# Fused attention and ternary feed-forward on eight cores: another order of the filler groups, and unread products in two waits at the start

**Profile.** One profiled execution on the slowest core, in us unless ns is written; L12 is line 12 of the kernel. 1 busy time (PEld: TensorE's weight loads), 2 busy tenths in 40 slices (PEclk: granted clock), 3 DMA queues, 4 the chain that ended last, 5 costly groups with the idle time before them and its releaser, 6 DMA issues.

```text
span 2074.3 us, 43127 instructions; the slowest of 8 cores (2068.6 to 2074.3 us)
## 1 busy us (share of the span) xinstructions
PE 2029.5 (98%) x17973; PEld 1071.9 (52%) x17984; DVE 793.7 (38%) x995; ACT 1922.1 (93%) x2100; POOL 118.6 (6%) x124
## 2 busy tenths in 40 slices
PE   6999999999999999999999999999999999999998
PEld 2545655565545665444455554455356654444443
DVE  2355455455585555422533321223433222224302
ACT  2999999999999999999999999999999999999620
POOL 1000030000020000010200000011200000001200
PEclk9999999999999999999999999999999999999999
DMA  9643373445655446543411112344211113433277
GB/s 151 180 142 127 120 193 113 138 138 146 197 140 160 147 139 205 177 138 118 102 38 51 47 43 96 104 131 127 43 41 47 57 42 97 134 101 98 86 219 259
DMA packets 146518, 250.56 MB, mean 121 GB/s; under 512 B 51346, under 2 KB 54418, under 8 KB 145428
## 3 DMA queue, kind: packets, MB, share of 16 engines
q1 hardware_dynamic: 140996, 226.82, 35.3%
q0 software_dynamic: 5328, 20.97, 4.9%
HBM read 220.75 MB, written 35.39 MB: 123 GB/s over the span
## 4 chain that ended last, share of the span: by engine, by line
PE 71%; ACT 18%; issue 7%; DMA 2%; DVE 2%; POOL 0%; DVEq 0%; POOLq 0%; ACTq 0%; SPq 0%
PE psO L847 30%; PE psF L717 20%; ACT PT L900 18%; PE psS L825 8%; PE psS L821 7%; PE psS L763 3%; PE psF L763 2%; DMA Wk_sb<-Wk 1%; DMA ring<-wq 1%; DVE rec L1093 0%; PE psS L795 0%; DMA x1T<-x1bf 0%; DVE Q L946 0%; DVE stats L1013 0%; DVE A L1099 0%
## 5 line engine op out<-in xcount | busy, mean ns | idle before, releaser
L900 ACT ACTIVATE PT<-psS 128x1024 bf16<-128x1024 f32 x2048 | 1895.2, 1038 | 36.9 <-PE psS L825 33.8
L847 PE MATMUL psO<-PT,V 64*128 64x512 bf16 x8192 | 1296.9, 376 | 1.3 <-ACT PT L900 0.9
L821 PE MATMUL psS<-Q,K 64*128 64x512 bf16 x2048 | 771.9, 377 | 15.8 <-ACT PT L900 10.9
L825 PE MATMUL psS<-Q,K 64*128 64x512 bf16 x2048 | 771.7, 377 | 0.0
L847 PEld LDWEIGHTS psO<-PT,V 64*128 64x128 bf16 x8192 | 486.8, 94 | 390.4 <-PE psO L847 17.1
L821 PEld LDWEIGHTS psS<-Q,K 64*128 64x128 bf16 x2048 | 191.3, 93 | 193.2 <-ACT PT L900 87.9
L717 PE MATMUL psF<-x1T,ring 64*128 64x512 bf16 x1536 | 281.8, 376 | 0.7 <-DMA x1T<-x1bf 0.6
L717 PE MATMUL psF<-ring,hT 64*128 64x512 bf16 x1536 | 256.2, 376 | 0.5 <-issue 0.5
L825 PEld LDWEIGHTS psS<-Q,K 64*128 64x128 bf16 x2048 | 191.8, 94 | 64.0
L1093 DVE RECIPROCAL rec<-o_sb 64x128 f32<-64x128 f32 x248 | 208.9, 903 | 4.6 <-DVE o_sb L1082 0.5
L988 DVE TENSOR_SCALAR hT<-psF,b1c 128x512 bf16<-128x512 f32 x96 | 67.7, 747 | 298.5 <-PE psF L717 298.5
(11 more groups left out here) (81 smaller groups left out, 802.1 us busy)
## 6 DMA issues: line engine op xcount, KB each, us to landing
ring<-wq SPq DMA_DIRECT2D x200, 512.0 KB, 3.8
Wch<-W SPq DMA_DIRECT2D x128, 512.0 KB, 4.8
wq<-qout SPq DMA_DIRECT2D x64, 256.0 KB, 5.2
x<-x POOLq DMA_DIRECT2D x16, 512.0 KB, 7.1
Q<-qs SPq DMA_DIRECT2D x60, 128.0 KB, 3.7
y<-x SPq DMA_DIRECT2D x14, 512.0 KB, 3.9
xT<-xT POOLq DMA_DIRECT2D x4, 1024.0 KB, 31.1
qs<-stg SPq DMA_DIRECT2D x30, 128.0 KB, 2.4
```

The source lines that it names most:

```text
L821: mm = e.matmul(psS[:, at:at + 512], K[0:64, k:k + 128], Q[0:64, q:q + 512], start=True, stop=True, tile_position=(0, 0))
L825: e.matmul(psS[:, at + 512:at + 1024], K[64:128, k:k + 128], Q[64:128, q:q + 512], start=True, stop=True, tile_position=(64, 0)).then_inc( ...
L847: return e.matmul(psO[:, half * 512:half * 512 + 512], V[lo:lo + 64, v:v + 128], PT[lo:lo + 64, at:at + 512], start=(g == 0 and first and ...
L900: e.activation(PT[:, (s % PTR) * 1024:(s % PTR) * 1024 + 1024], psS[:, (s % 2) * 1024:(s % 2) * 1024 + 1024], AF.Exp, scale=SOFT_SCALE)._w ...
```

**Timings so far.**

| | us |
|---|---|
| median of 3 runs (2074.37 to 2198.72) | 2077.86 |
| the profiled execution's own time | 2075.87 |
| its span, slowest core (cores 2068.6 to 2074.3) | 2074.3 |
| TensorE (PE) busy | 2029.5 (98%) |
| ScalarE (ACT) busy | 1922.1 (93%) |
| VectorE (DVE) busy | 793.7 (38%) |
| GpSimd (POOL) busy | 118.6 (6%) |

**Computes.**

```python
# x: (2, 8192, 1024); per attention block of 1024 rows, 16 heads of 64
Q = (x @ Wq + bq) / 32;  K = x @ Wk + bk;  V = x @ Wv + bv      # read as (heads, 64, 1024)
w = softmax(Q^T K);      a = (w V^T) reshaped to (rows, 1024)
x = layernorm(x + a @ Wo + bo)
# feed-forward with ternary weights: quantize(W) = clip(round(W / (mean|W| + eps)), -1, 1)
h = relu(x @ quantize(W1)^T + b1)                               # 4096 wide
x = layernorm(x + h @ quantize(W2)^T + b2)
```

**Change tried.**

- In blocks 0 to 2 the first two or five `f1` groups are split into an `e2` half on columns 0 to 255 (output tiles 0 and 1), which can start before tiles 2 and 3 are normalised, and a `g2` half on columns 256 to 511. A slot of either counts half in the plan.
- The plan's rate goes from 3.26 to 3.2 slots a step, for the last 480 steps to 3.261. Near the end of a query tile a group with few slots left is held back for products with V.
- GpSimd's adds of `bo` and `b2` to the residual wait until VectorE has taken a group's results, and come at other groups.
- The first half of Wk is loaded in two pieces with a semaphore each.
- `keep_busy`: six products that nobody reads, after the bias rows and after the first queries. VectorE adds the first query tile's bias to both banks before it turns to the second tile's.

```diff
-RATE = 3.26
+RATE = 3.2
+LAST = HSTEPS * NB - 480
+LAST_RATE = 3.261
-PREP_AT = 30
+PREP_AT = 26
+HELD = 9
+SPAN = 6
+SPLIT = [(0, 2), (0, 2), (3, 2)]
+HIDDEN = {"e1": (0, 384), "f1": (0, 512), "g1": (384, 512), "e2": (0, 256), "g2": (256, 512)}
+B2_BEHIND = (6, 8, 10, 12)
+HALF = ("e2", "g2")
+def ffn_groups(h):
+    front, n = SPLIT[h][0], sum(SPLIT[h])
+    return ([("o", h, t) for t in range(3)] + [("e2", h, i) for i in range(front)] + [("o", h, 3)]
+            + [("e2", h, i) for i in range(front, n)] + [("g2", h, i) for i in range(n)]
+            + [("f1", h, i) for i in range(n, 16)] + [("f2", h, i) for i in range(4)])
...
-            credit = min(credit + (URGENT_RATE if GROUPS[G] in URGENT else RATE), 4.5)
+            credit = min(credit + (URGENT_RATE if GROUPS[G] in URGENT else RATE if s < LAST else LAST_RATE), 4.5)
...
+            left = (slots_of(GROUPS[G]) - k) * (0.5 if GROUPS[G][0] in HALF else 1) if fill else 0
+            held = left <= HELD and 128 - u % 128 < SPAN + 1.7 * left
-            if value and (not fill or due[u] + late <= s + len(row) / 3):
+            if value and (not fill or held or due[u] + late <= s + len(row) / 3):
...
-                    if (name, i) == ("f1", 0):
-                        filler_step = s + LN_GAP
+                    if name in HALF and i == 0:
+                        filler_step = max(filler_step, at[GIDX["o", h, 1 if name == "e2" else 3]][-1] + LN_GAP)
...
-            load_cols("k", 0, 4096, sWk[0])
+            load_cols("k", 0, 2048, sWk[0])
+            load_cols("k", 2048, 2048, sWk[1])
...
+                    if (kind, h) == ("q", 2) or (kind, i) in (("f2", 2), ("f2", 3)) or kind == "o" and i >= 1:
+                        e.wait_ge(vEv, TAKEN[ENDS[s]] + 2)
...
+                    if kind == "f1" and i in B2_BEHIND:
+                        e.wait_ge(vEv, TAKEN[ENDS[s]] + 2)
+                        add_b2(h, B2_BEHIND.index(i))
...
+            def keep_busy(n, st, mv_):
+
+                for _ in range(n):
+                    e.matmul(psO[:, 0:512], st, mv_, start=True, stop=True)
+
             bias_rows()
+            keep_busy(6, ones[0:1, :], rec[0:1, 0:512])
             for G in range(NPRO - 1):
                 whole_group(G)
             first_queries(NPRO - 1)
+            keep_busy(6, xT[0][:, 0:128], W["v"][:, 0:512])
...
-                for tile, ps in enumerate(out_banks(G)):
-                    e.wait_ge(pF if tile else pQ, G + 1 if tile else 1)
-                    for p in range(2):
+                for p in range(2):
+                    for tile, ps in enumerate(out_banks(G)):
+                        if p == 0:
+                            e.wait_ge(pF if tile else pQ, G + 1 if tile else 1)
```

More of the change, by code:

```diff
@@ L47, in slots_of @@
     return {"f2": 64, "s": 1}.get(group[0], 16)
-def ffn_groups(h, first=0):
-    return ([("o", h, t) for t in range(first, 4)] + [("f1", h, i) for i in range(16)]
-            + [("f2", h, i) for i in range(4)])
+SPLIT = [(0, 2), (0, 2), (3, 2)]
[7 more added lines that the diff above has]
+            + [("f1", h, i) for i in range(n, 16)] + [("f2", h, i) for i in range(4)])
 PRO = [("kh", 0, 0), ("kh", 0, 1), ("v", 0, 0), ("q", 0, 0)]
@@ L73 @@
         + [("g1", NB - 1, i) for i in range(E1)] + [("f2", NB - 1, i) for i in range(4)])
-HIDDEN = {"e1": (0, 384), "f1": (0, 512), "g1": (384, 512)}
 GROUPS = PRO + ATT + TAIL
@@ L159, in plan @@
                             filler_step = max(filler_step, at[GIDX["f2", h - 1, i // 2 * 2 + 1]][-1] + X_LAG)
-                    if (name, i) == ("f1", 0):
-                        filler_step = s + LN_GAP
+                    if name in HALF and i == 0:
+                        filler_step = max(filler_step, at[GIDX["o", h, 1 if name == "e2" else 3]][-1] + LN_GAP)
             else:
                 break
-            clock += 1
-            credit -= 1
+            slot = 0.5 if kind == "fill" and GROUPS[row[-1]][0] in HALF else 1
+            clock += slot
+            credit -= slot
         rows.append(row)
@@ L202, in is_free @@
         near = (s - 1, s, s + 1, s + 2) if long else (s - 1, s, s + 1)
-        return not (s in norm or any(n in ends or n in taken for n in near))
+        return not (s in norm or any(n in ends or n in taken for n in near)
+                    or s in NORM_OF and GROUPS[NORM_OF[s]][0] in ("o", "f2"))
     for p in range(NB * NP - 1):
@@ L231 @@
 CHUNKS = [c for G, (kind, h, i) in enumerate(GROUPS)
-          for c in ([(G, i, True)] if kind in HIDDEN else
-                    [(G, 16 + (i % 2) * 8 + k, k == 7) for k in range(8)] if kind == "f2" else [])]
+          for c in ([(GIDX["g2", h, i], i, True, G)] if kind == "e2" else
+                    [] if kind == "g2" else
+                    [(G, i, True, G)] if kind in HIDDEN else
+                    [(G, 16 + (i % 2) * 8 + k, k == 7, G) for k in range(8)] if kind == "f2" else [])]
 CHUNK = {}
-for number, (G, _, _) in enumerate(CHUNKS):
+for number, (G, _, _, first) in enumerate(CHUNKS):
     CHUNK.setdefault(G, number)
-CHUNK_INC = [sum(1 for _, _, last in CHUNKS[:c + 1] if not last) for c in range(len(CHUNKS))]
+    CHUNK.setdefault(first, number)
+CHUNK_INC = [sum(1 for _, _, last, _ in CHUNKS[:c + 1] if not last) for c in range(len(CHUNKS))]
 def chunk_use(c, last):
-    at, i = FILL_AT[CHUNKS[c][0]], CHUNKS[c][1]
+    at, i = FILL_AT[CHUNKS[c][0 if last else 3]], CHUNKS[c][1]
     return at[15 * last] if i < 16 else at[i % 8 * 8 + 7 * last]
@@ L348, in build_nc @@
         sW = {"o": sem("sWo")}
-        sWk, sWv = [sem(f"sWk{i}") for i in range(2)], [sem(f"sWv{i}") for i in range(4)]
+        sWk, sWv = [sem(f"sWk{i}") for i in range(3)], [sem(f"sWv{i}") for i in range(4)]
         sWq = [sem(f"sWq{i}") for i in range(3)]
@@ L401, in _ @@
             load_cols("v", 2048, 2048, sWv[1])
-            load_cols("k", 4096, 4096, sWk[1])
+            load_cols("k", 4096, 4096, sWk[2])
             load_cols("v", 4096, 2048, sWv[2])
@@ L458, in _ @@
                         add_bo(0, i)
-                    if kind == "o":
-                        add_b2(h, i)
                     if kind == "f2" and i % 2 == 1:
@@ L463, in _ @@
                         load_x1(h + 1, i)
[L464 to L469, removed]
+                    if kind == "f2" and i >= 2:
+                        add_bo(h + 1, i - 2)
+                    if kind == "o" and h >= 1 and i in (1, 2):
+                        add_bo(h, i + 1)
+                    if kind == "o" and h == NB - 1:
+                        add_b2(h, i)
+                    if kind == "f1" and i in B2_BEHIND:
+                        e.wait_ge(vEv, TAKEN[ENDS[s]] + 2)
+                        add_b2(h, B2_BEHIND.index(i))
             inverse_std(3, 1)
@@ L530, in load_chunk @@
                 if c >= WR:
-                    G, _, ends = CHUNKS[c - WR]
+                    G, _, ends, _ = CHUNKS[c - WR]
                     if ends:
@@ L672, in _ @@
             OPERANDS = {"s": sum_operands, "k": proj_operands, "kh": proj_operands, "q": proj_operands, "v": proj_operands, "o": out_operands,
-                        "e1": ffn1_operands, "f1": ffn1_operands, "g1": ffn1_operands, "f2": ffn2_operands}
+                        "e1": ffn1_operands, "f1": ffn1_operands, "g1": ffn1_operands, "e2": ffn1_operands,
+                        "g2": ffn1_operands, "f2": ffn2_operands}
             def group_inputs(G):
@@ L679, in group_inputs @@
                     e.wait_ge(sXT[h % 3], 16 * (h // 3 + 1))
-                if kind == "kh" and i % 2 == 0:
-                    e.wait_ge(sWk[i // 2], 16)
+                if kind == "kh" and G >= NPRO:
+                    e.wait_ge(sWk[2], 16)
                 if kind == "v" and h == 0:
@@ L690, in group_inputs @@
                 if kind in HIDDEN:
-                    if i == 0 or (kind, h, i) == ("f1", NB - 1, E1):
+                    if kind == "e2" and i == 0:
+                        e.wait_ge(sX1T[0], 32 * h + 16)
+                        e.wait_ge(sX1T[1], 32 * h + 16)
+                    elif i == 0 or (kind, h, i) == ("f1", NB - 1, E1):
                         e.wait_ge(sX1T[0], 32 * (h + 1))
@@ L716, in one @@
                     first = k == 0
-                    return e.matmul(out[:, 0:1] if kind == "s" else out, st, mv_, start=first, stop=(k == n - 1), tile_position=(lo, 0))
+                    width = 1 if kind == "s" else 256 if kind in HALF else 512
+                    return e.matmul(out[:, 0:width], st, mv_, start=first, stop=(k == n - 1), tile_position=(lo, 0))
                 group_inputs(G)
@@ L757, in whole_group @@
                         chunk_input(G, kc)
+                    if kind == "kh" and kc % 4 == 0:
+                        e.wait_ge(sWk[kc // 4], 16)
                     for tile, out in enumerate((X, Y)):
@@ L947, in first_queries @@
                                                   bq_bc[lo:lo + 64, tile * 512:tile * 512 + 512], ALU.add)
```

(12 more changed lines are left out.)

**Effect.** The kernel needs nearly the same time, 0.25% less.

| | before | after |
|---|---|---|
| median time, us | 2075.7 (13 runs) | 2071.11 (13 runs) |
| ratio after / before | | 0.9975 (95% interval 0.9965 to 0.9986) |
| span, slowest core, us | 2074.3 | 2069.6 |

The change gains 0.25%, about 5 us. I had forecast 14. In some executions of either kernel one half of the chip ran at a lower granted clock and the time was up to 17% longer; the medians count them, the ratios do not.

What follows compares the result with a forecast made beforehand. The prediction took ScalarE's pace of 0.91 us a step as the bound, with TensorE almost equally full. From 2077.86 it subtracted 3.5 (start), 9 (middle) and 1 (held groups, GpSimd adds): about 2064 us, range 2052 to 2077.

Steps and rivals of the forecast that it cites:

- The bound: Between first and last exponential: ScalarE's own pace is 0.91 us a step; the excess, some 38 us, is what the change can reach.
- The middle: Steps between the exponentials: lower rate saves 20 us at most, put at 9; held groups and GpSimd adds 1 us.
- The start: Before the first exponential: split Wk, VectorE's new order and unread products together save 3 to 4 us.
- The unread products: At the start: they fill the gap before the scores, after which the clock was 0.51; may save 3 us.
- The row that I read: At the start: TensorE waits for half of Wk until 19.64 us, then runs 16 products at half speed, 6.38 us.
- the query weights land no sooner: At the start: Wk in two pieces starts TensorE some 4 us earlier, but full DMA gives most of that back.
- VectorE's new order: On the way to the first scores: reordered first adds take out two of 0.7 us, saving 1.4 us.
- The strongest way to the other side: Tile ends or last 480 steps: lower rate leaves projection and first-layer work over, causing waits; time about 2085 us.

**Why the prediction was wrong.**

**Main cause of the outcome.** The measured 5 us come from the lower filler rate, through the middle of the kernel, where TensorE stands idle less often. With the rate alone raised from 3.2 to 3.24 slots a step the kernel took 1.0002 of the time before in place of 0.9975. From step 64 to the last exponential, TensorE's idle time was 14.7 us before, 5.2 with the change and 11.9 with the rate at 3.24, while its busy time stayed at 1820.1, 1821.1 and 1820.6 us. The work of the stage is the same for every plan, 8,322 to 8,324 slots with the scores; a lower rate only spreads the filler over more steps, so that fewer of them stand nearly empty while they wait for ScalarE. The plans show it: between step 64 and the last, the steps with at most two slots beside the scores are 81 before, 39 with the change and 67 with the rate at 3.24, and the stage takes 1834.8, 1826.3 and 1832.6 us.

The rate could not have been lowered by itself. The plan of the kernel before leaves groups over at any rate below about 3.24; with the holding of groups and the higher rate of the last 480 steps all of them find a place down to 3.21, and with the split groups as well at 3.2. So these parts pay by the rate that they allow. What the holding of groups and GpSimd's later adds give apart from that was not tried.

**The bound: some 38 us above ScalarE's pace of 0.91 us a step, which the change could reach.** This holds, and for both engines. When nothing holds ScalarE up, its exponentials start 0.904 us apart, which makes 1,793 us for the stage. TensorE's record lasts 0.376 us, but at full pace two products side by side, one slot, take 0.216 us (three slots in 0.65), before:

```profile
L717 PE MATMUL psF<-Wk_sb,xT x46: 376/376/387, 50.1 to 59.9; 64*128 64x512 bf16 x46
1907.50 0.65 PE psF L717 x6
```

At that pace its 8,322 slots are 1,798 us of the 1834.8. So the stage lost 37 us before, of which only 14.7 show as idle time, and still loses 28. An estimate from these rows says why 3.2 is a good rate: 4.2 slots with the scores are 0.907 us of TensorE, about ScalarE's 0.904, while 4.26 are 0.920.

**The middle: 9 us, and 1 for the held groups and GpSimd's adds.** About right in size, 8.5 us from step 64 on, but partly by luck: no sum stood behind the 9, and its reason was wrong. I had argued that the work stays the same, so that only gaps filled by the split groups count. With no group split and a rate of 3.21 the kernel took 0.9970 of the time before (0.9959 to 0.9981), no worse than the full change. The stage took 1827.2 us, 0.9 more than with the split, and its idle time was 8.4 us. Filling the gaps with split groups accounts for at most about 3 of the 9.5 us of idle removed, and for nothing that the time shows.

**The start: 3 to 4 us gained.** This is the step that failed by most. No gain shows: with the start put back as before, the kernel took 0.9975 of the time before, the same as with it. These times leave room for 3 us to either side, and the traces speak against a gain. The first exponential starts 2.3 us later than before and the first 64 steps win back 0.4; in an execution with the old start and the new plan, step 64 came at 106.9 us, with the new start at 106.7. Term by term:

- The unread products were priced as free filling. The first six have float32 operands, and the trace shows twelve records in 10.57 us, 1.76 us a product, which hold TensorE until 22.3 us, past the landing of Wk. The Trainium skill, "FP8 and Floating Point Precision", section "TensorE Precision Notes", says that true FP32 takes 4 passes through the array. The trace is in line with that: 1.76 us is 4.4 times the 0.40 us that one of the sixteen Wk products took on the slowest core before, though at which clock the float32 products ran no row shows.
- The row that I read, a wait for Wk and then half pace, was that of the slowest core. Six of the eight cores already waited before for the last piece of the query weights, 0.2 to 1.4 us, until 34.0 to 35.1 us; one of them (core 2):

```profile
35.05 1.02 PE L780 MATMUL psF<-Wq_sb,xT 128*128 128x512 bf16 x4 [1.37 <-DMA Wq_sb<-Wq]
```

- With the six float32 products left out, TensorE did start on Wk at 16.6 us on the slowest core, but waited 1.07 and 2.09 us for the pieces of Wq; the last came at 35.5 us. That part of the argument, that the query weights land no sooner, held: the first exponential came only 0.7 us sooner than with the products, and the time, 0.9965 of before (0.9950 to 0.9981), can't be told from that of the full change. It also takes most of the 1.4 us of VectorE's new order with it: on the six cores that waited, 1.6 to 2.4 us lay between the query products and the scores before, and 1.6 with the new order and no unread products.
- The six before the scores do hold up the clock. Without either set the granted clock from 39 to 45 us is 0.50 to 0.56 on all eight cores, at or near the lower of its two levels (1.2 of 2.4 GHz); with both it is 1.00 on seven cores and 0.77 on the slowest. "The default state is throttled, and activity releases the throttle", says the Trainium skill, "TensorE: Matmul & The Clock Gate", section "What's actually happening"; these clocks agree. Core 0 without and with them:

```profile
39.00:45.00 6.00, 5.30 (x24) 1.92 (x26) 1.54 (x3) 3.39 (x4) 0.00 (x0) 0.50 0.95 152
39.00:45.00 6.00, 4.01 (x30) 1.61 (x29) 3.98 (x6) 3.35 (x4) 0.00 (x0) 1.00 1.01 173
```

- But they save 1.9 us in the first 32 steps and cost 0.7 us ahead of them, 1.1 us in all where I put 3. Even that is from one execution of each kernel, and two executions of one start differ by as much: 35.9 and 37.3 us for the first 32 steps.

**The strongest way to the other side** (work left over by the lower rate) did not come: the last 192 steps take 175.5 us against 177.5 before.

In sum, 14 us were forecast as 3.5 for the start and 10 for the middle. Median cores show -1.9, +8.5 and -1.5 for the tail, which makes 5. The forecast of 2064 us was also counted from 2077.86, the median of three runs; thirteen runs give 2075.7.

**What to carry to other kernels.**

When two engines are both nearly full, add up the work of each at its closest distance from start to start, not by its busy time: here that gives 1,793 and 1,798 us in a stage of 1,835, and at these paces no plan can win more than what is left above the larger of them. Here a filler rate at which a step costs both engines about the same beat a higher one, which runs ahead and then leaves steps empty. Products that nobody reads are not free where weights or scores stand behind them: look at their type and at what lands next before you price them. And read a start on all cores: the slowest one may wait for something else than the others.

**What the runs showed of the hardware that I had not expected.**

- Float32 products on a single row took 1.76 us each for 512 columns (10.57 us for six, in twelve records), and 10 us of them did not bring TensorE to full pace. The sixteen Wk products behind them took 5.0 to 6.6 us on the eight cores, against 4.9 to 6.4 behind a wait before; the next sixteen took 3.62. One core of each kernel, after (core 4) and before (core 2):

```profile
22.11 6.55 PE L797 MATMUL psF<-Wk_sb,xT 128*128 128x512 bf16 x16
19.24 4.94 PE L763 MATMUL psF<-Wk_sb,xT 128*128 128x512 bf16 x16 [9.03 <-DMA Wk_sb<-Wk]
```

- A wait for a weight piece can cost more than itself. Without the float32 products, behind 1.9 to 2.3 us of it, four products took 1.86 or 1.87 us on five of the eight cores where four had taken 1.02, and on the slowest six unread ones 2.77 us. On the other three cores, with waits of 1.85 to 2.33 us, four took 1.02 to 1.04.
- On one core of the profiled execution after, VectorE stood 8.8 us for the first piece of a weight to be quantised, and that core needed 39.5 us for its first 32 steps against 35.4 on the median core. It became the slowest core:

```profile
DVE gcol L1105 <- DMA Wch<-W: 8.8, 1, 8.8
```
